# Count steps spread evenly over the relation layer's halves, and fewer stashed halves with four key buffers in the attention layer

## The chip, the core and the metric

The kernel runs as one program on one core of a Trainium2 chip. The metric is device time in microseconds, the median of a few runs. Engines are named as the profile names them: PE is TensorE's matmul, PEld its weight load, DVE is VectorE, ACT is ScalarE, POOL is GpSimd and SP is SyncE, the last used here for DMAs alone.

## What is computed

A graph of 3125 nodes with 128 features and 100000 edges sorted by destination goes through four graph layers, each followed by a residual addition and a layer norm. The first weighs neighbours by edge weight, the second has a weight matrix per edge type (8 of them, called the relation layer here), the third is two mean aggregations, the fourth is attention over the edges. Cut to the two that matter:

```python
# relation layer
H = jnp.einsum('nd,rhd->nrh', entity_emb, W)
msg = H[src, edge_type] + b[edge_type]
out = jnp.zeros_like(entity_emb).at[dst].add(msg)
x = _layernorm(x + relation, axis=-1)
# attention layer
key = (features @ W_w + W_b).reshape(n, h, f_out)
e = leaky_relu(s_dst[dst] + s_src[src] + a_b, 0.2)
m = jax.ops.segment_max(e, dst, num_segments=n)
e_exp = jnp.exp(e - m[dst])
out = segment_sum(e_exp / denom[dst] * key[src], dst)
```

## The kernel before

Nodes lie in 25 blocks of 128. Edges lie in chunks of 128, and a chunk that spans two blocks is worked twice, which makes 806 steps. A step gathers 128 rows, one for each edge, builds a 128 x 128 one-hot of the destinations and adds its product with the rows to the block's sums in PSUM (`acc`). Eight steps are a half; there are 100 halves of eight and one of six, 101 in all. Every engine runs its own list of instructions, written out by hand, and they meet at counting semaphores.

**Relation layer.** GpSimd gathers the rows of all 101 halves by indirect DMA (L565 to L572) from `rel_tab` into four buffers: two in `rows`, two in `hout`. Half `it` from the fourth on waits for TensorE's half `it - 4` (L567). VectorE builds one-hots (`prepare_half`, L861), TensorE multiplies (`half`, L1293, matmuls at L1301). Beside this the layer counts how many edges go from each source to each group of eight destinations, a table that the two mean aggregations use later. Counting goes by 792 windows, two of them to a pair. For a pair, VectorE makes five one-hots (`make_counts`, L910) and ScalarE three (L676 to L688), TensorE multiplies them into `aux` (`count_pair`, L1318, matmul L1323), and VectorE adds the result onto a stage slot (`flush_counts`, L916, L921) that SyncE stores in `count_tab` (L454 to L458). `aux` holds one pair, so TensorE waits until the pair before is flushed (L1321). The slots of one-hots are three (`PAIRS`), the stage slots six (`CSLOTS`). The order is fixed by loops: 44 bodies (`WLOOPS`) of two halves and nine pairs (`WPH`), over the halves 6 to 93. Halves 0 to 5 come before, while the windows' fields are turned by TensorE (`turn_nodes`, after halves 3 and 4) and read back by VectorE; halves 94 to 100 come after it with no counting beside them (L1042, L1348). When all 101 are done VectorE adds the residual (L1045) and the norms follow; SyncE waits for the count stores and loads the table in pieces of 3200 KB.

**Attention layer.** Once the keys are in `key_tab`, GpSimd gathers the key rows of the first 50 halves (`STASHED`), while VectorE and TensorE compute the scores (L1109 to L1141) and the running maxima (L1150 to L1164). ScalarE's queue stores each half in `stash` in DRAM (L698 to L701). Then GpSimd gathers 25 columns of `in_max` out of `prefix_tab` (L588), for which it waits until the maxima are stored; VectorE needs `in_max` before it can start the attention loop. GpSimd then gathers the other 51 halves (L592 to L597) into the two buffers of `rows`; half `i` of these waits for the product of the one two before it.

```python
for i in range(HALVES - STASHED):
    if i < 2:
        pool.wait_ge(stored[i], 16 * (STASHED // 2))
    else:
        pool.wait_ge(msg_ready, 2 * i - 3)
    keys_half(STASHED + i, i % 2)
```

The attention loop has 101 turns that take a fresh half and a stashed half by turns, 50 + 0, 51 + 1 and so on. In a turn (`attend`, L1190) VectorE makes the one-hots (L1194), reads back the destinations' values that TensorE expanded, forms the exponent (L1199 to L1208), builds the turned one-hot of the next turn (L1188), multiplies the key rows with the probabilities (L1214, which waits for the keys) and splits the probabilities in three parts. SyncE loads the destinations' row of the next turn but one and the next stash half (L516 to L531). TensorE expands and multiplies (L1514 to L1523). VectorE's loop body holds four turns.

## Time and profile before

| what | value |
|---|---|
| median of 3 runs | 3719.43 us (3713.3 to 3723.32) |
| the profiled execution's own time | 3716.82 us |
| its span, first to last instruction | 3714.7 us |
| VectorE busy | 2839.3 us, 76% of the span |
| TensorE matmul busy | 2663.1 us, 72% |
| GpSimd busy | 2215.2 us, 60% |
| ScalarE busy | 1423.5 us, 38% |
| relation layer's gathers | 1038.5 to 2105.4 us |
| attention layer's gathers | 2561.6 to 3673.2 us |
| TensorE's granted clock, mean | 0.75 |

The profile is one execution. Times are from its first instruction. A busy share is the time in which an engine has an instruction running; the pauses between a GpSimd gather and the next (0.30 us) are not in it. A row of the timeline has start, duration, engine and line, what is written and read, and in brackets the idle time of the engine before it with what ended it; "issue" means nothing that the profile shows. The chain of waits follows the work that ended last back to what released it.

### The profile page before, as it was taken

How to read it: one execution, taken by the hardware profiler on the slowest of the kernel's cores; microseconds unless marked ns; L12 is line 12 of the kernel's file. 1: busy time of each engine (PE TensorE's matmuls, PEld its weight loads, DVE VectorE, ACT ScalarE, POOL GpSimd, SP SyncE). 2: the span in 40 equal slices, each digit the busy share in tenths (PEclk: the TensorE clock that was granted, in tenths of full speed). 3: DMA queues.
4: the chain of work that ended last, by engine and by line, in shares of the span. 5: the costliest groups of instructions: out<-in, count | busy, mean ns of one | idle time of the engine just before them, and what ended most of it. 6: DMA issues, size and time to landing. Idle time of an engine off the chain costs nothing.

```text
span 3714.7 us, 74697 instructions
## 1 busy us (share of the span) xinstructions
PE 2663.1 (72%) x13590; PEld 2154.9 (58%) x13591; DVE 2839.3 (76%) x8367; ACT 1423.5 (38%) x3425; POOL 2215.2 (60%) x2263
## 2 busy tenths in 40 slices
PE   0799999989746666666666389894887712778774
PEld 0677777754334555545455368783887602777774
DVE  5899999970447888888888689207999823999998
ACT  0699999950106666666666110101000000222221
POOL 2688888840067777777767400003777777777774
PEclk6899999999866665665656679896656755777776
DMA  6233333358224444444444436353777643666563
GB/s 125 83 119 118 119 119 120 120 218 299 101 82 128 138 137 137 135 135 134 136 132 136 167 138 255 146 220 93 239 240 237 216 156 115 193 195 194 191 198 102
DMA packets 363613, 582.08 MB, mean 157 GB/s; under 512 B 63088, under 2 KB 285966, under 8 KB 357232
## 3 DMA queue, kind: packets, MB, share of 16 engines
q1 hardware_dynamic: 297736, 443.21, 35.2%
q0 software_dynamic: 53680, 109.61, 11.5%
q10 hardware_dynamic: 12144, 28.65, 2.1%
q8 instruction: 22, 0.36, 0.0%
q14 instruction: 31, 0.25, 0.0%
HBM read 368.84 MB, written 212.39 MB: 156 GB/s over the span
## 4 chain that ended last, share of the span: by engine, by line
DVE 26%; POOL 25%; PE 22%; issue 19%; DVEq 5%; DMA 1%; ACT 1%; SPq 1%; ACTq 0%; POOLq 0%
POOL arena L576 22%; DVE arena L921 6%; PE aux L1323 5%; DVE T L1062 4%; DVE arena L884 4%; PE acc L1417 4%; PE acc L1391 4%; PE acc L1402 4%; DVE arena L913 3%; DVE arena L875 2%; PE acc L1301 2%; DVE arena L877 1%; POOL hout L570 1%; PE acc L1378 1%; POOL arena L570 1%
## 5 line engine op out<-in xcount | busy, mean ns | idle before, releaser
L576 POOL DMA_INDIRECT arena<-key_tab,idx_src x808 | 820.1, 1015 | 715.7 <-DMA key_tab<-Y 458.4
L1402 PE MATMUL acc<-arena 128*128 128x200 f32 x3168 | 654.9, 348 | 32.5 <-DVE arena L884 8.7
L560 POOL TENSOR_SCALAR arena<-T,arena 128x128 f32<-128x128 f32 x594 | 562.9, 957 | 150.0 <-PE acc L1402 119.3
L570 POOL DMA_INDIRECT arena<-rel_tab,idx_rel x406 | 397.6, 979 | 375.0 <-DMA rel_tab<-T 242.1
L1402 PEld LDWEIGHTS acc<-arena 128*128 128x128 f32 x3168 | 513.3, 189 | 174.2 <-issue 117.5
L1323 PE MATMUL aux<-arena 128*128 128x200 bf16 x1584 | 314.4, 348 | 289.4 <-DVE arena L921 289.2
L570 POOL DMA_INDIRECT hout<-rel_tab,idx_rel x400 | 389.1, 973 | 145.2 <-issue 117.5
L921 DVE SCALAR_TENSOR_TENSOR arena<-arena,src_block,aux 128x200 f32<-128x200 f32 x792 | 333.1, 421 | 139.7 <-PE aux L1323 77.8
L1323 PEld LDWEIGHTS aux<-arena 128*128 128x128 bf16 x1584 | 170.1, 127 | 390.5 <-DVE arena L921 375.9
L645 ACT ACTIVATE arena<-T,arena 128x200 f32<-128x200 f32 x992 | 386.7, 446 | 0.0
L678 ACT ACTIVATE arena<-cell_no,arena 128x128 bf16<-128x128 f16 x1191 | 385.5, 386 | 0.4 <-ACT arena L688 0.2
L1459 PE MATMUL acc<-s_src,arena 128*128 128x100 f32 x1612 | 323.1, 382 | 79.3 <-DVE arena L1112 73.3
L688 ACT ACTIVATE arena<-arena,ones 128x384 bf16<-128x384 bf16 x396 | 243.3, 614 | 354.1 <-PE aux L1323 351.5
L1459 PEld LDWEIGHTS acc<-s_src,arena 128*128 128x128 f32 x1612 | 300.5, 287 | 101.8 <-DVE arena L1112 101.8
L913 DVE TENSOR_SCALAR arena<-cell_no,arena 128x200 bf16<-128x200 f16 x1588 | 337.2, 292 | 0.0
L884 DVE SCALAR_TENSOR_TENSOR arena<-arena,src_block,acc 128x200 f32<-128x200 f32 x792 | 327.0, 413 | 10.9 <-PE acc L1402 3.5
L875 DVE TENSOR_SCALAR arena<-T,arena 128x128 f32<-128x128 f32 x992 | 333.1, 354 | 0.0
L1504 PE MATMUL acc<-arena 128*128 128x128 f32 x1616 | 309.4, 369 | 30.0 <-DVE arena L1214 27.3
L1504 PEld LDWEIGHTS acc<-arena 128*128 128x128 f32 x1616 | 285.9, 274 | 39.1 <-issue 36.4
L657 ACT ACTIVATE arena<-arena,ones 128x400 f32<-128x400 f32 (+1 forms) x396 | 282.2, 713 | 61.9 <-PE acc L1402 61.9
L1301 PE MATMUL acc<-hout,arena 128*128 128x128 f32 x800 | 206.4, 413 | 62.1 <-DMA hout<-rel_tab,idx_rel 34.1
L1495 PE MATMUL aux<-node_parts,arena 128*128 x808 | 110.0, 188 | 194.7 <-DVE arena L1188 187.5
(288 smaller groups left out, 3868.0 us busy)
## 6 DMA issues: line engine op xcount, KB each, us to landing
weight_tab<-arena SPq DMA_DIRECT2D x792, 100.0 KB, 1.7
count_tab<-arena SPq DMA_DIRECT2D x792, 100.0 KB
arena<-count_tab SPq DMA_DIRECT2D x24, 3200.0 KB, 10.4
arena<-rel_rows SPq DMA_DIRECT2D x101, 512.0 KB
arena<-lo_rows SPq DMA_DIRECT2D x100, 512.0 KB, 4.5
arena<-weight_tab SPq DMA_DIRECT2D x24, 1600.0 KB, 7.5
stash<-arena ACTq DMA_DIRECT2D x50, 512.0 KB, 5.0
T<-stash SPq DMA_DIRECT2D x50, 512.0 KB, 3.7
```

The lines of the kernel that those rows point to most:

```text
L560: nc.gpsimd.tensor_scalar(hot_key[:, w % HOTS, 1, :], cell_no[:, 0:P], key_col[:, 1, w:w + 1], weight_col[:, 1, w:w + 1], ALU.is_equal, AL ...
L570: nc.gpsimd.indirect_dma_start(message[it % 4][:, k, :], None, rel_tab.rearrange("n (r f) -> (n r) f", r=R), bass.IndirectOffsetOnAxis(ap= ...
L576: nc.gpsimd.indirect_dma_start(rows[:, p, k, :], None, key_tab, bass.IndirectOffsetOnAxis(ap=idx_src[:, t:t + 1], axis=0)).then_inc(gather ...
L645: last = nc.scalar.activation(off_cell[:, s_, v, :], cell_no[:], ACT.Abs, bias=cell_col[:, chunk, ds(at, 1)], scale=-1.0)
L875: last = V.tensor_scalar(hot_key[:, u, k, :], cell_no[:, 0:P], key_col[:, k, ds(w, 1)], weight_col[:, k, ds(w, 1)], ALU.is_equal, ALU.mult)
L884: V.scalar_tensor_tensor(weight_stage[:, u, :], weight_stage[:, (u - 1) % WSLOTS, :], keep_row[:, ds(w, 1)], acc[:, u * 512:u * 512 + CW], ...
L913: last = V.tensor_scalar(hot_node[:, s_, v, :], cell_no16[:], node_col[:, v % WK, ds(w + v // WK, 1)], None, ALU.is_equal)
L921: V.scalar_tensor_tensor(count_stage[:, u + v, :], count_stage[:, (u + v - 1) % CSLOTS, :], keep_row[:, ds(w + v, 1)], aux[:, v * 256:v * ...
L1323: last = M.matmul(aux[:, v // WK * 256:v // WK * 256 + CW], hot_lo[:, i % PAIRS, v, :], hot_node[:, i % PAIRS, v, :], start=v % WK == 0, s ...
L1402: last = M.matmul(acc[:, i % WSLOTS * 512:i % WSLOTS * 512 + CW], hot_key[:, i % HOTS, k, :], key_cell[:, i % HOTS, k, :], start=k == 0, s ...
L1459: last = M.matmul(acc[:, col:col + NB * H], onehot_t[:, p, k * P:(k + 1) * P], s_src[:].rearrange("p b h -> p (b h)"), start=True, stop=True)
L1504: M.matmul(acc[:, ds(blk[k] * D, D)], onehot[:, p, k, :], msg[:, p, k, :], start=False, stop=True, skip_group_check=True)
```

## The change

Two parts. In the relation layer the count steps go over 98 halves (3 to 100) in place of 88: 49 loop bodies of two halves and eight pairs, four pairs in each half, 784 windows in place of 792; the last body is written out, with one whole half, one half of six steps and one pair behind it. The slots become four (`CPAIRS`) and the stage slots eight, which moves `hot_lo` and `off_lo` into `prefix`. The windows' fields are turned after halves 1 and 2.

In the attention layer 44 halves are stashed in place of 50. A pattern `FRESH` takes 28 of each 50 turns as fresh, evenly spread, and the halves are now taken in their own order, 0 to 100. Fresh halves have four buffers: the two of `hout` and the two of `rows`. Two of them (`AHEAD`) are gathered before `in_max`. SyncE's part is written out, and VectorE's loop has two bodies of 50 turns.

```diff
-STASHED = HALVES // 2
+TURNS = HALVES // 2
+STASHES = 22
+FRESH = [(i + 1) * (TURNS - STASHES) // TURNS > i * (TURNS - STASHES) // TURNS for i in range(TURNS)] * 2 + [True]
+FRESH_HALVES = [half for half in range(HALVES) if FRESH[half]]
+STASH_HALVES = [half for half in range(HALVES) if not FRESH[half]]
+STASHED = len(STASH_HALVES)
+AHEAD = 2
...
-WLOOPS = 44
-WPH = 9
-WN = 2 * WPH * WLOOPS
+WLOOPS = 49
+WPH = 8
+CN = 2 * WPH * WLOOPS
+WN = 792
...
+CPAIRS = 4
-CSLOTS = 6
+CSLOTS = 8
...
+        of_two = [sum(it % 4 == u for it in range(HALVES)) for u in (2, 3)]
+        fresh_keys = [(message[2], gathered[1][2], of_two[0] * 16 * HALF), (message[3], gathered[1][3], of_two[1] * 16 * HALF),
+                      (message[0], gathered[4][0], STASHES * 16 * HALF), (message[1], gathered[4][1], STASHES * 16 * HALF)]
...
+            for half in range(HALVES - 1):
+                sp.wait_ge(turned_hot_ready, half + 1)
+                if half + 2 < HALVES:
+                    rel_half(half + 2, half % 2)
+                if not FRESH[half] and STASH_HALVES.index(half) + 2 < STASHED:
+                    sp.wait_ge(msg_ready, half + 1)
+                    stash_half(STASH_HALVES.index(half) + 2, STASH_HALVES.index(half) % 2)
...
+            for n, half in enumerate(STASH_HALVES):
+                if n >= 2:
+                    pool.wait_ge(stored[n % 2], n // 2 * 16)
+                keys_half(half, rows[:, n % 2], gathered[4][n % 2])
+
+            for n, half in enumerate(FRESH_HALVES):
+                if n == AHEAD:
+                    pool.wait_ge(prefix_stored, 16)
+                    pool.wait_ge(ends_ready, 1)
+                    for b in range(NB):
+                        nc.gpsimd.indirect_dma_start(in_max[:, b, :], None, prefix_tab,
+                                                     bass.IndirectOffsetOnAxis(ap=ends_i[:, b:b + 1], axis=0)).then_inc(in_max_loaded, 16)
+                if 2 <= n < 4:
+                    pool.wait_ge(stored[n - 2], 16 * (STASHED // 2))
+                if n >= 4:
+                    pool.wait_ge(msg_ready, FRESH_HALVES[n - 4] + 1)
+                to, arrived, _ = fresh_keys[n % 4]
+                keys_half(half, to, arrived)
...
+            def count_windows(j, halves):
                 for i in range(WPH):
-                    for h in range(2):
-                        if i == (2, 6)[h]:
-                            prepare_half(1, j * 2 + (2 * WFIRST + 1 + h), (1 + h) % 2, HALF)
+                    if i % (WPH // 2) == 1 and i // (WPH // 2) < halves:
+                        h = i // (WPH // 2)
+                        prepare_half(1, j * 2 + (WFIRST + 1 + h), (WFIRST + 1 + h) % 2, HALF if halves == 2 else REST)
                     w = j * (2 * WPH) + 2 * i
-                    make_counts(w + 2, (i + 1) % PAIRS)
+                    make_counts(w + 2, (i + 1) % CPAIRS)
...
+            with dve.Fori(0, WLOOPS - 1) as j:
+                count_windows(j, 2)
+            count_windows(WLOOPS - 1, 1)
...
+            with dve.Fori(0, 2) as j:
+                for i in range(TURNS):
+                    n = sum(FRESH[0:i]) if FRESH[i] else i - sum(FRESH[0:i])
+                    if FRESH[i]:
+                        keys, arrived, until = fresh_keys[n % 4]
+                        landed = j * ((TURNS - STASHES) // 4 * 16 * HALF) + (until + (n // 4 + 1) * 16 * HALF)
+                    else:
+                        keys, arrived, landed = stash_rows[:, n % 2], stash_in[n % 2], j * (STASHES // 2 * 16) + (n // 2 + 1) * 16
+                    attend(j * TURNS + i, i % 2, arrived, landed, keys, more=j * (TURNS // 2) + (i + 1) // 2)
...
                 half(0, 0, 0, HALF)
                 half(1, 0, 1, HALF)
+                turn_nodes(0, 3)
                 half(2, 0, 2, HALF)
-                half(3, 0, 3, HALF)
-                turn_nodes(0, 3)
-                half(4, 1, 0, HALF)
                 turn_nodes(3, NODE_ROUNDS)
-                half(5, 1, 1, HALF)
...
+                def half_with_pairs(j, h, n):
+                    def between(k):
+                        if k % 2:
+                            count_pair(j * (2 * WPH) + (h * (WPH // 2) + k // 2), h * (WPH // 2) + k // 2)
+
+                    it = WFIRST + h
+                    half(j * 4 + it, j + it // 4, it % 4, n, between)
+
                 with pe.Fori(0, WLOOPS // 2) as j:
                     for h in range(4):
-                        def between(k):
...
+                        half_with_pairs(j, h, HALF)
+                half_with_pairs(WLOOPS // 2, 0, HALF)
+                half_with_pairs(WLOOPS // 2, 1, REST)
+                for k in range(REST // 2, WPH // 2):
+                    count_pair(WLOOPS // 2 * (2 * WPH) + WPH // 2 + k, WPH // 2 + k)
```

## Rows read from the trace of the kernel before

**Rows 1.** The page, chain that ended last, shares of the span by line.

```profile
POOL arena L576 22%; DVE arena L921 6%; PE aux L1323 5%; DVE T L1062 4%; DVE arena L884 4%; PE acc L1417 4%; PE acc L1391 4%; PE acc L1402 4%; DVE arena L913 3%; DVE arena L875 2%; PE acc L1301 2%; DVE arena L877 1%; POOL hout L570 1%; PE acc L1378 1%; POOL arena L570 1%
```

**Rows 2.** Busy time by stretch; stretches are counting part and attention loop.

```profile
core 0: us, PE busy (x) PEld busy (x) DVE busy (x) ACT busy (x) POOL busy (x), PEclk, DMA share, GB/s
...
1516.92:2058.10 541.18, 347.40 (x1707) 270.02 (x1705) 464.19 (x1787) 339.35 (x905) 385.96 (x403) 0.61 0.47 134
...
3127.09:3674.70 547.61, 433.75 (x3200) 392.05 (x3200) 497.56 (x1715) 151.99 (x304) 415.64 (x402) 0.74 0.59 188
```

**Rows 3.** Who waited for whom, GpSimd: us in total, times, longest us.

```profile
POOL arena L576 <- issue: 257.3, 807, 2.9
...
POOL hout L570 <- PE acc L1301: 27.6, 16, 3.0
POOL arena L570 <- PE acc L1301: 13.7, 14, 2.4
```

**Rows 4.** GpSimd's groups, in the attention loop and from 1089.3 to 2104.

```profile
L576 POOL DMA_INDIRECT arena<-key_tab,idx_src x408 | 424.1, 1040 | 129.6 <-issue 129.6
...
L570 POOL DMA_INDIRECT hout<-rel_tab,idx_rel x384 | 371.4, 967 | 140.3 <-issue 112.7 <-PE acc L1301 27.6
```

**Rows 5.** Timeline of GpSimd, first gathers of halves 4, 46 and 100.

```profile
1089.31 0.94 POOL L570 DMA_INDIRECT arena<-rel_tab,idx_rel  x1 [0.30 <-issue]
...
1517.35 0.98 POOL L570 DMA_INDIRECT hout<-rel_tab,idx_rel  x1 [0.73 <-PE acc L1301]
...
2096.04 0.94 POOL L570 DMA_INDIRECT arena<-rel_tab,idx_rel  x1 [0.30 <-issue]
```

**Rows 6.** Timeline of VectorE, flushes of three pairs in a row.

```profile
1135.73 0.98 DVE L921 SCALAR_TENSOR_TENSOR arena<-arena,src_block,aux 128x200 f32<-128x200 f32 x2 [0.25 <-PE aux L1323]
...
1138.90 0.97 DVE L921 SCALAR_TENSOR_TENSOR arena<-arena,src_block,aux 128x200 f32<-128x200 f32 x2
...
1141.01 0.98 DVE L921 SCALAR_TENSOR_TENSOR arena<-arena,src_block,aux 128x200 f32<-128x200 f32 x2 [0.25 <-PE aux L1323]
```

**Rows 7.** Line L921: duration ns min/median/max, first and last start us.

```profile
L921 DVE SCALAR_TENSOR_TENSOR arena<-arena,src_block,aux x792: 401/422/424, 1123.4 to 2070.3; 128x200 f32<-128x200 f32 x198
```

**Rows 8.** The chain in order of time, end of the relation layer.

```profile
2102.28 3.13 DMA arena<-rel_tab,idx_rel
2105.65 2.94 PE acc L1301 x12
2108.61 3.50 DVE Y L1045
```

**Rows 9.** Timeline of GpSimd in the attention layer.

```profile
2561.59 1.28 POOL L576 DMA_INDIRECT arena<-key_tab,idx_src  x1 [458.36 <-DMA key_tab<-Y]
...
2712.51 0.94 POOL L576 DMA_INDIRECT arena<-key_tab,idx_src  x1 [2.94 <-issue]
...
3045.58 0.94 POOL L576 DMA_INDIRECT arena<-key_tab,idx_src  x1 [0.30 <-issue]
...
3085.53 0.95 POOL L589 DMA_INDIRECT in_max<-prefix_tab,ends_i  x1 [0.30 <-issue]
...
3116.76 0.94 POOL L576 DMA_INDIRECT arena<-key_tab,idx_src  x1 [0.30 <-issue]
```

**Rows 10.** Timeline of VectorE, its first instruction after in_max.

```profile
3118.27 0.26 DVE L1168 TENSOR_TENSOR in_max<-in_max,has 128x100 f32<-128x100 f32 x1 [103.72 <-DMA in_max<-prefix_tab,ends_i]
```

**Rows 11.** DMA issues: KB, median us from issue to landing.

```profile
prefix_tab<-arena SPq DMA_DIRECT2D x1, 1612.0 KB, 5.9
```

**Rows 12.** Who waited for whom, VectorE from 3116 on: us, times, longest.

```profile
DVE arena L1194 <- issue: 10.9, 24, 0.5
DVE arena L1214 <- DMA arena<-key_tab,idx_src: 7.9, 9, 2.4
```

**Rows 13.** Timeline of VectorE and GpSimd at the multiplication L1229.

```profile
3123.69 3.48 DVE L1229 TENSOR_TENSOR Y<-Y,p_self 128x3200 f32<-128x3200 f32 x1
...
3124.28 3.71 POOL L576 DMA_INDIRECT arena<-key_tab,idx_src  x1 [0.30 <-issue]
```

**Rows 14.** The chain in order of time, end of the attention loop.

```profile
3669.18 3.97 DMA arena<-key_tab,idx_src
```

More of the change, by code:

```diff
@@ L340, in gnn_kernel @@
             "nodes_hot lo_off lo_hot counts_added counts_flushed group_counted group_reduced degrees_known")
-        counts_stored = [sem(f"counts_stored{u}") for u in range(PAIRS)]
+        counts_stored = [sem(f"counts_stored{u}") for u in range(CPAIRS)]
         counts_loaded = [sem(f"counts_loaded{u}") for u in range(ABUFS)]
@@ L451, in _ @@
                     sp.dma_start(rel_tab[ds((i * GB + k) * P, P), :], h_slot[k]).then_inc(products_stored[k], 16)
-            for u in range(PAIRS):
+            for u in range(CPAIRS):
                 sp.nop().then_inc(counts_stored[u], 32)
@@ L580, in _ @@
             pool.wait_ge(table_stored[4], 16 * GROUPS)
-            for half in range(STASHED):
-                if half >= 2:
-                    pool.wait_ge(stored[half % 2], half // 2 * 16)
-                keys_half(half, half % 2)
-            pool.wait_ge(prefix_stored, 16)
-            pool.wait_ge(ends_ready, 1)
-            for b in range(NB):
-                nc.gpsimd.indirect_dma_start(in_max[:, b, :], None, prefix_tab,
-                                             bass.IndirectOffsetOnAxis(ap=ends_i[:, b:b + 1], axis=0)).then_inc(in_max_loaded, 16)
@@ L916, in flush_counts @@
             def flush_counts(w, pair, u, stores):
[L917 removed]
+                dve.wait_ge(counts_added, pair + (CPAIRS + 1))
                 dve.wait_ge(counts_stored[u // 2], stores)
@@ L1188, in turned_hot, with attend @@
                 V.tensor_scalar(hot_t[:, p, :], rel_bc[:, p, :], iota_part[:, 0:1], None, ALU.is_equal).then_inc(turned_hot_ready, 1)
-            def attend(turn, half, p, arrived, count, keys, more=None):
+            def attend(turn, p, arrived, count, keys, more=None):
                 dve.wait_ge(half_done[4], turn + 1)
@@ L1230, in _ @@
                             p_self[:].rearrange("p b h -> p (b h)")[:, :, None].to_broadcast([P, NB * H, D // H]), ALU.mult)
[L1231 to L1235 removed]
+            with dve.Fori(0, 2) as j:
[7 more added lines that the diff above has]
+                    attend(j * TURNS + i, i % 2, arrived, landed, keys, more=j * (TURNS // 2) + (i + 1) // 2)
+            keys, arrived, until = fresh_keys[(len(FRESH_HALVES) - 1) % 4]
+            attend(2 * TURNS, 0, arrived, until + ((len(FRESH_HALVES) - 1) // 4 + 1) * 16 * HALF, keys)
             dve.wait_ge(half_done[4], 2 + HALVES)
@@ L1512, in _ @@
             pe.nop().then_inc(expanded, 1)
-            expand(0, blocks(STASHED), 0)
-            with pe.Fori(0, STASHED) as j:
-                ahead, now = blocks(j), blocks(j + STASHED)
+            expand(0, blocks(0), 0)
+            with pe.Fori(0, TURNS) as j:
+                ahead, now = blocks(j * 2 + 1), blocks(j * 2)
                 pe.wait_ge(dest_vals_read, j * 2 + 1)
@@ L1518, in _ @@
                 attend(j * 2, now, 0)
-                ahead, now = blocks(j + (STASHED + 1)), blocks(j)
+                ahead, now = blocks(j * 2 + 2), blocks(j * 2 + 1)
                 pe.wait_ge(dest_vals_read, j * 2 + 2)
```

94 lines of the change are left out of this document (26 added, 68 removed).

## The prediction

> **What bounds the kernel now.** The change touches two layers. I read the chain of waits first, then the busy time by stage, then GpSimd's waits, then single instructions at the borders.
>
> The chain of waits puts 22% of the span on L576, GpSimd's gathers of key rows, and has no other line above 6% [rows 1]. VectorE is the busier engine by stage, with 464.19 of 541.18 us in the counting part of the relation layer and 497.56 of 547.61 us in the attention loop [rows 2]. A gather keeps GpSimd for about 0.95 us and the next begins 0.30 us later, so a half of eight costs at least 8 x 1.25 = 10.0 us of GpSimd, and GpSimd's busy share leaves those pauses out. It is fuller than the share says.
>
> GpSimd's waits tell the layers apart [rows 3]. In the relation layer it waited 27.6 + 13.7 = 41.3 us for TensorE (L1301), 30 times. In the attention layer the 807 gathers after the first waited for no engine; their 257.3 us are 807 x 0.30 = 242 plus 15 of a few long pauses. The mean gather took 967 ns in the relation layer and 1040 ns in the attention loop [rows 4].
>
> **Relation layer.** GpSimd began half 4 at 1089.31 and half 46 at 1517.35, 42 halves at 10.19 us, without a wait; from there it has to wait for its buffers, up to 3.0 us at a time [rows 3], until half 100 at 2096.04 [rows 5]. What it waits for is the count chain: TensorE makes a pair of windows in aux, VectorE flushes it and makes the next pair's one-hots. One pair to the next is 2.11 us (1138.90 to 1141.01), and 3.17 us where the four one-hots of a half are built between (1135.73 to 1138.90) [rows 6]. The 792 flushes run from 1123.4 to 2070.3 [rows 7], so nine pairs and two preparations take 946.9 / 395.5 x 9 = 21.55 us, 10.77 us a half against GpSimd's 10.19. After the last flush seven halves are left without count work, and the end hangs on the gathers: the last one, at 2102.28, takes 3.13 us to landing, six matmuls take 2.94 us and L1045 starts at 2108.61 [rows 8].
>
> The change takes one pair out of each loop body: 21.55 - 2.11 = 19.44 us, 9.72 us a half. That is less than 10.19, so GpSimd becomes the bound and its waits go. It keeps its 0.30 us pauses: 41.3 - 30 x 0.30 = 32.3 us is what can go. Halves 3 to 5 and 94 to 100 now have count work beside them; the 22 ns by which the mean gather [rows 4] exceeds the undisturbed 0.945 us make 8 x 0.022 x 10 = 1.8 us. Half 100 starts at 2096.04 - 32.3 + 1.8 = 2065.5.
>
> What is late next is the tail, where cover is lost. Half 99 lands when half 100 has started plus 3.13 - 0.95 - 0.30 = 1.9, at 2067.4. Its first two matmuls (0.49 each, 2.94 / 6), the first pair's matmuls (0.9, an estimate from 2.11 less the flush of 0.98 [rows 6] and its hand-over) and three steps of 2.11 + 3.17 + 2.11 end at 2076.7. Half 100 has landed by then (2065.5 + 5 x 1.25 + 3.13 = 2074.9). It starts 0.5 later, does 1.0 + 0.9 and three more steps of 2.11 (three pairs in the half, the fourth behind it), to 2085.4, and VectorE, in order, flushes (0.25 + 0.98) before L1045, at 2086.7. So this layer gives 2108.6 - 2086.7 = 22 us: 30.5 from the gathers, less 8.5 of counts that stood in front of the tail before. Four fewer pairs cost nothing separately. SyncE's stores of the last counts and its waits on counts_stored move behind the last flush; the 3.2 MB loads are first used after the normalizations and the projection that follow L1045, which cover them. Bounds: 30.5 if the tail hides the counts, 0 if the chain stays the bound. The fourth slot, the eight stage slots and the moved buffers only let ScalarE and SyncE run further ahead; TensorE waits on VectorE here, not on those, so I cost them at nothing. Turning the fields after half 1 instead of half 3 starts the counts earlier, which only helps the chain keep up.
>
> **Attention layer.** GpSimd issues 400 gathers for the stash, 25 of in_max and 408 for the loop; the change makes it 352 + 16, then 25, then 440. The sum, 833, stays. Stash half 46 started at 3045.58, in_max at 3085.53 and the loop's first gather at 3116.76 [rows 9]. In_max now starts where half 46 did, 39.95 us earlier, and so does VectorE's loop. prefix_tab is stored by then: VectorE's wait for in_max, 103.72 us up to 3118.27 [rows 10], began at 3014.6 when the prefix was ready, and the store lands in 5.9 us [rows 11].
>
> But GpSimd never waited, so the four halves that it leaves out ahead of the loop it does in the loop. Before, 51 halves from 3116.76 to 3670.2 took 553.4 us, 10.85 each: 51 x 9.99 = 509.5 and 43.9 of excess. After, 55 halves start at 3076.8. If the excess belongs to VectorE's instructions, whose number is the same, the end is 3076.8 + 549.5 + 43.9 = 3670.2, no change. If it goes with GpSimd's own time, 55 x 10.85 = 596.8 ends at 3673.6, 3.4 later. If the gathers ran at the relation layer's 967 ns (10.18 a half, plus 5 for the long pauses), it would be 3641.7, 28.5 earlier. I take 0: excess follows VectorE's work. The plainest case is the multiplication L1229, 3.48 us from 3123.69, beside which a gather took 3.71 us [rows 13].
>
> VectorE's loop can be faster: 547.61 us for 101 turns [rows 2] less 10.9 of loop issue and 7.9 of waiting for keys [rows 12] is 5.24 us a turn, 529 us. It gets 3674.7 - (3127.1 - 40.0) = 587.6. So about 58 us of new waiting appear at L1214, and the start that is 40 us earlier is given back. Fresh half n waits for the turn that used half n - 4; at the start GpSimd reaches its fifth fresh half at 3076.8 + 2 x 10.85 = 3098.5, and turn 1 ends at 3087.1 + 2 x 5.24 = 3097.6, so the four buffers hold. The last turn is still a fresh half that waits for the last gather (3669.18, 3.97 to landing [rows 14]). Six stash stores and loads fewer were not waited for. SyncE's list keeps the old order of waits (hot row, next row, product, stash row), so a late product delays no row that is needed before it.
>
> VectorE's turns are now written out 50 to a loop body instead of four. Straight code isn't free on this chip: GpSimd's written-out gathers show a pause of 2.94 us at 2712.51 where 0.30 is the rule [rows 9]. VectorE has the 58 us to hide such pauses. The Trainium skill, Runtime: NRT & Kernel Launch, "Instruction fetch mechanics", calls sequential fetch hidden and taken branches costly; by it the loop body would save the 10.9 us of loop issue, and the end would still be GpSimd's. It would leave the third rival below no chance; the row of 2.94 us keeps it one.
>
> **Sum.** -22 + 0 on a profiled execution of 3716.8 us (span 3714.7) is 3695. The median of the three runs shown, 3719.4, is 2.6 above that execution; against it the forecast is 3697.
>
> **Rivals.**
> 1. *The count chain stays the bound.* Counts begin near 1097 (half 3 has landed and the fields are turned). If a half takes 10.3 us instead of 9.72, the flushes end at 1097 + 98 x 10.3 = 2106 and the gain is gone: 3716 to 3719. For it: TensorE must wait at each half for its rows and reload eight block numbers, and one pair has 2.11 us already. Against: 1.0 + 0.9 + 7.4 = 9.3 us from landing to the last pair leaves 0.9.
> 2. *The attention layer gains.* With VectorE idle a tenth of the loop the gathers meet it less, and half or all of the 28.5 us come: 3668 to 3683. If GpSimd isn't the bound at all, the 40 us come too: 3657. Against: it had no wait in 807.
> 3. *VectorE's straight code is the bound, slower.* If each pause were 2.9 us and came so often that the turn rose from 5.24 to 5.82 us, the 58 us would be used up. For slower by over 11 us it must also eat the 22: 6.15 us a turn, 0.91 of pauses, 2.9 us at every third turn; then 3731. GpSimd's own pauses stand 112 gathers apart; at some 30 VectorE instructions a turn one in four turns (0.7) would give 3709, which is why this counts.
> 4. *The order doesn't do what it says*: the first fresh halves wait for stored stashes or early turns. That costs GpSimd at most a half, 10 us: 3707.
>
> Chances: forecast 0.60, first rival 0.14, second 0.14, third 0.07 (0.05 of it slower by over 0.3%), fourth 0.05. 0.3%, 11 us, is about what a measurement of this kernel can tell from no change. Faster by more needs under 3708: the forecast, the second rival and some of the fourth, 0.79; within, 0.16; slower, 0.05. The range 3672 to 3714 reaches over the forecast's own (3686 to 3706) to most of rivals 1, 2 and 4.
>
> **What the changed profile would show.** Right: no or hardly any wait of L570 for L1301; half 100's gathers from about 2065; the last flush just ahead of L1045 near 2087, 2 us behind the last matmul of a half; in_max 40 us earlier against the layer's first key gather; L576 still without waits, its 1108 us from first gather to last unchanged within 5; L1214 waiting 50 to 60 us for keys. Wrong: L570 still waiting for TensorE; a layer from first key gather to last that is over 10 us shorter; VectorE pauses "issue" of 2 us and more in the loop with GpSimd waiting for its product.

## The result, and the profile after

The median went from 3720.07 us (3713.3 to 3723.32) to 3680.14 us (3678.37 to 3681.18), four runs each: a ratio of 0.9895, with a 95% interval of 0.9877 to 0.9912. The forecast was 3697, in a range of 3672 to 3714. The profiled execution took 3681.07 us with a span of 3679.2, against 3716.82 and 3714.7: 35.5 less in the span, where the medians differ by 39.9. The four single runs of before scatter over 10 us.

The span cut at the starts of four instructions that both kernels have gives where the 35.5 went. Line numbers moved with the change: L570, L576, L921, L1045 and L1214 are now L577, L583, L929, L1053 and L1222.

| stretch | before | after | difference | forecast |
|---|---|---|---|---|
| start to first relation gather | 1038.5 | 1039.7 | +1.2 | 0 |
| first relation gather to residual addition | 1070.1 | 1041.5 | -28.6 | -22 |
| residual addition to first key gather | 453.0 | 454.5 | +1.5 | 0 |
| first key gather to last | 1107.6 | 1096.3 | -11.3 | 0 |
| last gather to end of span | 45.6 | 47.3 | +1.7 | 0 |

**Relation layer.** First the waits of GpSimd in the kernel after (us in total, times, longest us):

```profile
POOL arena L577 <- issue: 117.7, 386, 0.3
POOL hout L577 <- issue: 116.8, 383, 0.3
...
POOL arena L577 <- PE acc L1315: 5.8, 19, 0.3
POOL hout L577 <- PE acc L1315: 5.2, 17, 0.3
```

In 36 places TensorE's half came last, but none took more than the 0.3 us that GpSimd pauses anyway. Before it was up to 3.0 [rows 3]. The busy time of the same stretch as in [rows 2], and a stretch of the attention loop:

```profile
core 0: us, PE busy (x) PEld busy (x) DVE busy (x) ACT busy (x) POOL busy (x), PEclk, DMA share, GB/s
1516.92:2058.10 541.18, 366.41 (x1714) 290.30 (x1715) 445.35 (x1708) 318.01 (x854) 410.95 (x428) 0.55 0.47 133
3087.00:3637.00 550.00, 410.07 (x3072) 371.67 (x3072) 475.24 (x1633) 144.53 (x289) 419.45 (x416) 0.75 0.56 178
```

In the counting part GpSimd issues 428 gathers where it issued 403, and VectorE works 445 us in place of 464. In the attention loop VectorE works 475 us of 550, where it worked 498 of 548. Half 100, and the end of VectorE's list for the layer:

```profile
2062.66 0.94 POOL L577 DMA_INDIRECT arena<-rel_tab,idx_rel  x1 [0.30 <-issue]
```

```profile
2075.18 0.88 DVE L929 SCALAR_TENSOR_TENSOR arena<-arena,src_block,aux 128x200 f32<-128x200 f32 x2 [0.54 <-PE aux L1337]
...
2077.07 0.88 DVE L929 SCALAR_TENSOR_TENSOR arena<-arena,src_block,aux 128x200 f32<-128x200 f32 x2
...
2078.76 0.88 DVE L929 SCALAR_TENSOR_TENSOR arena<-arena,src_block,aux 128x200 f32<-128x200 f32 x2
...
2080.44 0.88 DVE L929 SCALAR_TENSOR_TENSOR arena<-arena,src_block,aux 128x200 f32<-128x200 f32 x2
2081.23 3.48 DVE L1053 TENSOR_TENSOR Y<-T,acc 128x3200 f32<-128x3200 f32 x1
```

Half 100 starts 33.4 us earlier than in [rows 5], and the residual addition follows the last flush with nothing between, as forecast. The tail from half 100 to it is 18.6 us: more than the 12.6 of before, less than the 21.2 forecast. The last flushes stand 1.89 and 1.69 us apart, not 2.11 as in the loop [rows 6]. The last body is written out, and its flushes take 0.88 us where the loop's take 0.98; the matmuls of the last two pairs besides ran at a granted clock of 1.00, four of them in 0.50 us, where four took 0.83 to 0.87 before that at 0.50 (1.00 is the 2.4 GHz level, 0.50 the 1.2 GHz level).

**Attention layer.** GpSimd's timeline: first key gather, the longest pause, in_max and the loop's first gather.

```profile
2535.69 1.29 POOL L583 DMA_INDIRECT arena<-key_tab,idx_src  x1 [465.69 <-DMA key_tab<-Y]
...
2686.58 0.94 POOL L583 DMA_INDIRECT arena<-key_tab,idx_src  x1 [2.86 <-issue]
...
3020.96 0.94 POOL L598 DMA_INDIRECT in_max<-prefix_tab,ends_i  x1 [0.30 <-issue]
...
3052.16 0.94 POOL L583 DMA_INDIRECT arena<-key_tab,idx_src  x1 [0.30 <-issue]
```

Its groups from there to the last gather, as in [rows 4]:

```profile
L583 POOL DMA_INDIRECT arena<-key_tab,idx_src x224 | 228.3, 1019 | 68.3 <-issue 68.3
L583 POOL DMA_INDIRECT hout<-key_tab,idx_src x216 | 218.7, 1013 | 65.8 <-issue 65.8
```

And VectorE's waits from 3050 on:

```profile
DVE in_max L1176 <- DMA in_max<-prefix_tab,ends_i: 63.6, 1, 63.6
DVE arena L1222 <- DMA hout<-key_tab,idx_src: 22.1, 9, 7.2
DVE arena L1222 <- DMA arena<-key_tab,idx_src: 18.8, 9, 4.2
...
DVE arena L1202 <- issue: 3.0, 1, 3.0
```

In_max comes 485.3 us after the layer's first gather, 38.7 earlier than the 523.9 of before, and the wait for it is 63.6 us where it was 103.72 [rows 10]. Nearly all of that is given back as waits for keys, 40.9 us in 18 of the 101 turns. But the layer's gathers themselves end 11.3 us sooner. Two things in GpSimd's rows give it. The gathers take less over the undisturbed 0.945 us: in the loop 408 had 38.6 us of such excess (1040 ns in the mean), 440 now have 31.2 (1019 and 1013 ns), while the stash part went from 17.9 to 19.2, so -6.1 in all. And of six pauses of 1.6 to 2.9 us three are gone, the three of the loop; the pauses' excess over 0.30 went from 11.5 to 6.2 us, -5.3. Before, the three of the loop stood 112 gathers apart:

```profile
3271.40 1.08 POOL L576 DMA_INDIRECT arena<-key_tab,idx_src  x1 [2.07 <-issue]
...
3423.07 1.05 POOL L576 DMA_INDIRECT arena<-key_tab,idx_src  x1 [2.10 <-issue]
...
3574.46 1.13 POOL L576 DMA_INDIRECT arena<-key_tab,idx_src  x1 [2.02 <-issue]
```

The chain at the end shows what the layer hangs on, the last gather and then one turn, as in [rows 14]:

```profile
3631.97 4.34 DMA hout<-key_tab,idx_src
3636.40 1.44 DVE arena L1222 x4
3637.85 0.24 issue
3638.09 3.39 PE acc L1518 x16
```

### The profile page after: what moved, and what is told of

Read it like the earlier page. It is cut to its first block, busy times and chain, and to the rows that moved or that the text cites. A ratio compares the mean times of both kernels' runs of the same rounds, so it can differ in the third digit from the quotient of the medians.

```text
span 3679.2 us, 73925 instructions
## 1 busy us (share of the span) xinstructions
PE 2660.6 (72%) x13574; PEld 2155.0 (59%) x13575; DVE 2835.3 (77%) x8339; ACT 1412.9 (38%) x3409; POOL 2207.1 (60%) x2263
## 4 chain that ended last, share of the span: by engine, by line
POOL 35%; DVE 20%; issue 19%; PE 18%; DVEq 3%; DMA 3%; ACT 1%; SPq 1%; ACTq 0%; POOLq 0%
POOL arena L583 16%; POOL arena L577 6%; POOL hout L583 6%; POOL hout L577 6%; DVE T L1070 4%; DVE arena L892 4%; PE acc L1431 4%; PE acc L1405 4%; PE acc L1416 3%; DVE arena L883 2%; PE acc L1315 2%; PE aux L1337 2%; DVE arena L929 2%; DVE arena L885 2%; DVE arena L921 1%
## 5 line engine op out<-in xcount | busy, mean ns | idle before, releaser
L583 POOL DMA_INDIRECT arena<-key_tab,idx_src x576 | 580.2, 1007 | 647.1 <-DMA key_tab<-Y 465.7
L577 POOL DMA_INDIRECT arena<-rel_tab,idx_rel x406 | 398.1, 981 | 365.6 <-DMA rel_tab<-T 242.1
L1337 PE MATMUL aux<-arena 128*128 128x200 bf16 x1568 | 321.9, 357 | 244.9 <-DVE arena L929 242.1
L577 POOL DMA_INDIRECT hout<-rel_tab,idx_rel x400 | 386.7, 967 | 122.0 <-issue 116.8
L929 DVE SCALAR_TENSOR_TENSOR arena<-arena,src_block,aux 128x200 f32<-128x200 f32 x784 | 329.9, 421 | 166.1 <-PE aux L1337 105.9
L1337 PEld LDWEIGHTS aux<-arena 128*128 128x128 bf16 x1568 | 179.8, 132 | 341.8 <-DVE arena L929 318.9
L1473 PE MATMUL acc<-s_src,arena 128*128 128x100 f32 x1612 | 306.9, 368 | 95.6 <-DVE arena L1120 90.3
L1473 PEld LDWEIGHTS acc<-s_src,arena 128*128 128x128 f32 x1612 | 285.0, 274 | 117.4 <-DVE arena L1120 117.4
L1518 PE MATMUL acc<-arena 128*128 128x128 f32 x1616 | 305.3, 366 | 61.8 <-DVE arena L1222 59.9
L921 DVE TENSOR_SCALAR arena<-cell_no,arena 128x200 bf16<-128x200 f16 x1572 | 340.8, 296 | 0.0
L583 POOL DMA_INDIRECT hout<-key_tab,idx_src x232 | 233.8, 1008 | 70.7 <-issue 70.7
L1315 PE MATMUL acc<-arena 128*128 128x128 f32 x812 | 217.0, 420 | 64.0 <-DMA arena<-rel_tab,idx_rel 61.7
```

The costliest lines, as they stand in the source:

```text
L577: nc.gpsimd.indirect_dma_start(message[it % 4][:, k, :], None, rel_tab.rearrange("n (r f) -> (n r) f", r=R), bass.IndirectOffsetOnAxis(ap= ...
L583: nc.gpsimd.indirect_dma_start(to[:, k, :], None, key_tab, bass.IndirectOffsetOnAxis(ap=idx_src[:, t:t + 1], axis=0)).then_inc(arrived, 16)
L929: V.scalar_tensor_tensor(count_stage[:, u + v, :], count_stage[:, (u + v - 1) % CSLOTS, :], keep_row[:, ds(w + v, 1)], aux[:, v * 256:v * ...
L1337: last = M.matmul(aux[:, v // WK * 256:v // WK * 256 + CW], hot_lo[:, i % CPAIRS, v, :], hot_node[:, i % CPAIRS, v, :], start=v % WK == 0, ...
L1473: last = M.matmul(acc[:, col:col + NB * H], onehot_t[:, p, k * P:(k + 1) * P], s_src[:].rearrange("p b h -> p (b h)"), start=True, stop=True)
L1518: M.matmul(acc[:, ds(blk[k] * D, D)], onehot[:, p, k, :], msg[:, p, k, :], start=False, stop=True, skip_group_check=True)
```

## The experiments

Ratios are to the kernel before on the same chip, with 95% intervals. Diffs are against the changed kernel unless said otherwise. The kernel before took 3719.13 us beside the first four experiments, 3718.23 beside the next four and 3716.02 beside the last four, against 3720.07 in the result, so a difference of a few us from the changed kernel's 3680.14 is not clear of scatter.

### The two parts alone

The first takes the constants, loops and buffers of the counting from the change and leaves the attention layer as it was; the second is the other half.

```diff
-WLOOPS = 44
-WPH = 9
+WLOOPS = 49
+WPH = 8
...
-CSLOTS = 6
+CSLOTS = 8
```

> Only the relation layer's part of the change; the attention layer is that of before. The changed kernel's trace puts L1045's successor 27.4 us earlier (2108.61 to 2081.23) and its attention layer, first key gather to last gather, 11.3 us shorter (1107.6 to 1096.3). Theory A, the two parts add up because each layer is bound by GpSimd's own list of gathers: 3720 - 27 = 3693 (ratio 0.9927), with the attention layer at 1107.6 +- 2. Rival B, the attention layer's 11 us are owed to how the relation layer ends: 3682, attention layer near 1096.

Measured: 3695.29 us, 0.9936 (0.9923 to 0.9950). First relation gather to residual addition 1042.0 us; attention layer 1107.6, as before, with a mean of 1032 ns in the loop (35.3 us of excess, where the same code had 38.6 in the kernel before) and its three pauses of 2.0 us in place.

```diff
-STASHED = HALVES // 2
+STASHES = 22
...
+AHEAD = 2
```

> Only the attention layer's part. Theory A: 3720 - 11 = 3709 (0.9970), attention layer 1096 +- 3 from first key gather to last gather, the three pauses of 2 us in the loop gone and 60 to 75 ns of excess for a gather in it. Rival B: 3720, attention layer 1107. My forecast on record gave this part 0 us; if it was right and the 11 us are chance, this reads 0.999 to 1.001.

Measured: 3709.68 us, 0.9975 (0.9966 to 0.9984). GpSimd still waits for TensorE in the relation layer, 38.7 us in 24 places, some 31.5 beyond its pauses; attention layer 1098.3, mean 1022 ns in the loop and no pause in it over 0.6 us. So the parts add up within the scatter: 23.8 and 9.5 us under the 3719.13 taken beside them, together 33.3, against 39.9 for both (35.5 in the span).

### More or fewer halves in the stash

```diff
-STASHES = 22
+STASHES = 26
```

> The changed kernel with 52 halves stashed in place of 44 (STASHES 26), 49 fresh. GpSimd's sum of gathers is the same. The loop starts 80 us later than in the changed kernel (8 halves of 10 us). Theory A, the end is GpSimd's as long as VectorE has time: it needs about 101 x 5.24 = 529 us and now gets 590 - 80 = 510, so VectorE becomes the bound and the kernel is about 20 us slower than the changed one: 3700 (against before 0.9947), and GpSimd waits for msg_ready. Rival C, VectorE's loop is the bound in the changed kernel already: 80 us slower, 3760.

Measured: 3720.03 us, 1.0010 (1.0001 to 1.0019), 40 more than the changed kernel and twice what was expected. The loop starts 81.3 us later. VectorE's wait for in_max grows, and there is none for keys:

```profile
DVE in_max L1176 <- DMA in_max<-prefix_tab,ends_i: 146.0, 1, 146.0
```

From the first product of the loop to the last is 528.9 us, which is what VectorE needs at least; 4.5 of it is one pause at L1202 behind turn 50, where its first body of 50 turns ends (the profile names TensorE for it, and the changed kernel has it as 2.96 us of "issue"). The changed kernel takes 570.6, from 3065.8 to 3636.4. So the slack is 41.7 us and not 58, and 81.3 - 41.7 = 39.6 is the time lost.

```diff
-STASHES = 22
+STASHES = 18
```

> The changed kernel with 36 halves stashed (STASHES 18), 65 fresh. The loop would start 80 us earlier, but the running maxima are ready only at about 3009 to 3015 in the changed kernel's time, and in_max waits for their store: GpSimd reaches in_max at about 2941, idles some 55 us until the store has landed, and that idle time is lost. Theory A: 3680 + 55 = 3735 (1.004). Rival C, VectorE bound: faster by the earlier start, 3660. Rival D, the idle time is made up by fewer collisions: 3700.

Measured: 3742.48 us, 1.0063 (1.0049 to 1.0077), 62 more than the changed kernel, 54.5 in the span. With eight halves fewer GpSimd comes to in_max before the maxima are stored:

```profile
POOL in_max L598 <- DMA prefix_tab<-arena: 60.4, 1, 60.4
```

In_max and all the gathers behind it come 60.4 us later on GpSimd's list. The runs reach from 3735.53 to 3744.31; the profiled one was the fastest, at the 3735 expected. Why the others take up to 9 us more stays open. The other end of the choice is set as well: eight halves are some 80 us of GpSimd and 60.4 of them became a gap, so the gap begins about two halves below 44.

### Work added to VectorE beside the counts

One-hots that nobody reads, one in every other pair and two in every pair:

```diff
+                if s_ % 2 == 0:
+                    for v in range(1):
+                        V.tensor_scalar(spare[:, s_, v, :], cell_no16[:], node_col[:, v, ds(w, 1)], None, ALU.is_equal)
```

> The changed kernel with one more VectorE one-hot (128 x 200, about 0.18 us) for every second pair of windows, written to spare space. It adds 0.36 us of VectorE to a half of the relation layer, 35 us in all. Theory A, GpSimd is the bound there at 10.15 us a half and the count chain needs 9.7: it is covered, +0 to +3 us. Rival C, the count chain sets the pace: +35 us.

Measured: 3681.62 us, 0.9908 (0.9891 to 0.9924); within 1.5 us of the changed kernel, and with an interval that overlaps its own.

```diff
+                if True:
+                    for v in range(2):
+                        V.tensor_scalar(spare[:, s_, v, :], cell_no16[:], node_col[:, v, ds(w, 1)], None, ALU.is_equal)
```

> Two more such one-hots for every pair: 1.44 us a half, 141 us in all. Theory A: the chain needs 9.7 + 1.4 = 11.1 us a half, over GpSimd's 10.15, and becomes the bound: about 98 x 0.95 = 93 us less the slack at the start, so +80 to +93, and GpSimd waits for TensorE again. Rival C: +141.

Measured: 3695.46 us, 0.9940 (0.9923 to 0.9956). Covered in part: 15 us more, where 80 to 93 were expected. VectorE's timeline in this kernel:

```profile
1700.73 0.98 DVE L934 SCALAR_TENSOR_TENSOR arena<-arena,src_block,aux 128x200 f32<-128x200 f32 x2 [0.20 <-issue]
...
1704.25 0.97 DVE L934 SCALAR_TENSOR_TENSOR arena<-arena,src_block,aux 128x200 f32<-128x200 f32 x2
...
1706.41 0.97 DVE L934 SCALAR_TENSOR_TENSOR arena<-arena,src_block,aux 128x200 f32<-128x200 f32 x2
```

A plain pair takes 2.15 to 2.16 us where it took 2.11, though VectorE has two more one-hots in it; the pair with the half's preparation takes 3.52 where it took 3.16. The wait for `aux` tells why. Changed kernel, then this one:

```profile
DVE arena L929 <- PE aux L1337: 105.9, 230, 1.9
```

```profile
DVE arena L934 <- PE aux L1342: 3.4, 8, 1.1
```

VectorE had been waiting a quarter of a microsecond in a plain pair, for matmuls that can start only when the one `aux` has been flushed. Its busy time rose by 118 us and its wait for `aux` fell by 102.5, so most of the added work went into that wait. The step is 0.85 of matmuls, 0.98 of flush and the hand-overs, and VectorE's own work lay beside that. So the step of 2.11 was not VectorE's work, and adding to VectorE shows in the pairs with a preparation alone. The loop body is 20.51 us, 10.25 a half, just over GpSimd's 10.15; the layer takes 1056.2 us in place of 1041.5. GpSimd was held up in only 4 places, 1.2 us: its half 100 starts at 2064.33, and the counts that lag behind it make a tail of 30.8 us in place of 18.6.

### Two fresh buffers in place of four

```diff
-                if 2 <= n < 4:
-                    pool.wait_ge(stored[n - 2], 16 * (STASHED // 2))
-                if n >= 4:
-                    pool.wait_ge(msg_ready, FRESH_HALVES[n - 4] + 1)
-                to, arrived, _ = fresh_keys[n % 4]
+                if n >= 2:
+                    pool.wait_ge(msg_ready, FRESH_HALVES[n - 2] + 1)
+                to, arrived, _ = fresh_keys[n % 2]
```

> The changed kernel with two buffers (those of hout) for fresh halves in place of four; everything else as changed, but a fresh half now waits for the product of the fresh half two before it. Fresh halves stand 1 or 2 turns apart, so GpSimd can run only some 3.5 turns, 18.7 us, ahead, less than two halves of 10.3. Theory A, four buffers are needed for GpSimd to run without a stop while VectorE waits for it: when VectorE uses half n at once GpSimd has just ended n, and n + 1 needs the buffer of n - 1, long free, so no wait is needed either: +0 to +3 us. Only in the first 10 turns, when VectorE is late, GpSimd waits, up to 10 us that are lost at the end. So +5, at most +12. Rival E, the end of the three 2 us pauses in the loop is owed to the four buffers: the pauses are back, +5 more.

Measured: 3706.38 us, 0.9969 (0.9959 to 0.9979), 26 more than the changed kernel; 5 to 12 were expected. GpSimd's timeline:

```profile
3070.90 0.94 POOL L583 DMA_INDIRECT hout<-key_tab,idx_src  x1 [20.89 <-DVE arena L1220]
...
3221.28 1.22 POOL L583 DMA_INDIRECT hout<-key_tab,idx_src  x1 [1.91 <-issue]
...
3372.37 0.94 POOL L583 DMA_INDIRECT hout<-key_tab,idx_src  x1 [1.94 <-issue]
...
3522.58 0.94 POOL L583 DMA_INDIRECT hout<-key_tab,idx_src  x1 [3.03 <-issue]
```

Two of the fresh halves are gathered ahead of in_max and fill both buffers, so the next must wait for VectorE's first turns: one wait of 20.89 us, which the expectation had at no more than 10. And the three pauses are back, 112 gathers apart, with 6.0 us of excess; 20.6 and 6.0 are the 26. So the pauses of the loop were gone because of the four buffers.

### Before, with VectorE's loop written out 20 turns to a body

The edit is against the kernel before; halves, buffers and order stay.

```diff
-            with dve.Fori(0, STASHED // 2) as j:
-                for s in range(2):
...
+            with dve.Fori(0, STASHED // 10) as j:
+                for i in range(10):
+                    s, n = i % 2, i // 2
```

> The kernel before, with VectorE's attention loop written out as 5 bodies of 20 turns in place of 25 of 4; order, buffers and SyncE unchanged. Theory P, the gain in the attention layer comes from VectorE's loop issue and its fixed rhythm against GpSimd (85 to 95 ns of excess for a gather before, 60 to 75 after): 3720 - 5 to 3720 - 11. Rival Q, it comes from the order, the buffers and the earlier start, which leave VectorE idle in between: no change, 0.999 to 1.001.

Measured: 3719.87 us, 1.0005 (0.9995 to 1.0014): no gain. Yet the gathers' excess in the loop fell, from 38.6 to 30.8 us, about as much as in the changed kernel. What VectorE did shows why nothing came of it:

```profile
3240.38 1.43 DVE L1194 TENSOR_TENSOR arena<-iota_row,rel_col 128x256 f32<-128x256 f32 x4 [4.35 <-PE acc L1509]
...
3349.78 1.43 DVE L1194 TENSOR_TENSOR arena<-iota_row,rel_col 128x256 f32<-128x256 f32 x4 [4.17 <-PE acc L1509]
...
3459.24 1.43 DVE L1194 TENSOR_TENSOR arena<-iota_row,rel_col 128x256 f32<-128x256 f32 x4 [4.09 <-PE acc L1509]
...
3568.90 1.43 DVE L1194 TENSOR_TENSOR arena<-iota_row,rel_col 128x256 f32<-128x256 f32 x4 [4.29 <-issue]
```

These pauses stand behind turns 20, 40, 60 and 80, wherever the body of 20 turns jumps back to its start. TensorE is named in three of them, but the product that L1194 waits for, that of two turns before, had ended before the pause began (at 3232.98 in the first). Each has one packet of the instruction queue (q14) in it; where the body of four turns jumped back, the pause was 0.45 us. So four long jumps cost 16.9 us where 24 short ones had cost 10.9, and VectorE takes 546.1 us from first product to last where it took 542.4. GpSimd's timeline:

```profile
3271.16 1.01 POOL L576 DMA_INDIRECT arena<-key_tab,idx_src  x1 [3.08 <-issue]
...
3423.15 0.94 POOL L576 DMA_INDIRECT arena<-key_tab,idx_src  x1 [4.12 <-issue]
...
3573.89 0.94 POOL L576 DMA_INDIRECT arena<-key_tab,idx_src  x1 [4.68 <-DVE arena L1214]
```

GpSimd's pauses stay and are longer, and the last wait is for VectorE. That engine has no slack in this kernel, and from the last gather to the end of the span there are 52.3 us (45.6 before). So the shorter gathers go with the written-out body of VectorE, and the vanished pauses with four buffers. In the two kernels whose body has four turns the loop's gathers took 1040 and 1032 ns in the mean, in the twelve with a longer body 1014 to 1023. That a gain of GpSimd's needs VectorE's earlier start to become time is argued from this run: here VectorE was the bound.

### What holds a gather up

Eighty instructions on VectorE that nobody reads, while it waits for in_max and GpSimd gathers the last of the stash. In the one kernel additions of two inputs, in the other multiplications of one:

```diff
+            for _ in range(80):
+                then(V.tensor_tensor(part("msg")[:, 0:256], zeros[:, 0:256], zeros[:, 256:512], ALU.add))
```

```diff
+            for _ in range(80):
+                then(V.tensor_scalar(part("msg")[:, 0:512], zeros[:, 0:512], 1.0, None, ALU.mult))
```

> The changed kernel with 80 additional VectorE instructions ahead of its wait for in_max, a stretch in which it has nothing to do: additions of two tiles in SBUF, 128 x 256 f32, about 0.4 us each. They are off VectorE's critical path and stand beside some 30 of GpSimd's gathers, which take 0.945 us there. Theory P, instructions with two inputs in SBUF hold up a gather: the mean there rises by 80 to 200 ns, 3 to 6 us in all, and in_max is that much later. Rival R, a gather is held up by any VectorE work: this run and the next (one input) rise alike.

> The same with 80 multiplications of one SBUF tile by a constant, 128 x 512 f32, of about the same duration (L1188's 1024 columns take 0.75 us). Theory P: gathers beside them stay within 10 ns of 0.945 us, as beside L1112 in the scoring part, and in_max isn't later. Rival R: they rise as in the run before. Rival S, the one-input f32 instructions are the ones that hold it up: they rise here and not there.

One run each: 3688.94 and 3687.38 us, too few for a statement on the time. The added groups:

```profile
L1175 DVE TENSOR_TENSOR arena<-zeros 128x256 f32<-128x256 f32 x80 | 34.0, 425 | 2.8
```

```profile
L1175 DVE TENSOR_SCALAR arena<-zeros 128x512 f32<-128x512 f32 x80 | 38.5, 482 | 2.8
```

and GpSimd beside the additions, then beside the multiplications:

```profile
2994.89 1.07 POOL L583 DMA_INDIRECT arena<-key_tab,idx_src  x1 [0.30 <-issue]
2996.27 1.07 POOL L583 DMA_INDIRECT arena<-key_tab,idx_src  x1 [0.30 <-issue]
```

```profile
2994.07 1.04 POOL L583 DMA_INDIRECT arena<-key_tab,idx_src  x1 [0.30 <-issue]
2995.41 0.94 POOL L583 DMA_INDIRECT arena<-key_tab,idx_src  x1 [0.30 <-issue]
2996.66 1.04 POOL L583 DMA_INDIRECT arena<-key_tab,idx_src  x1 [0.30 <-issue]
2998.00 0.94 POOL L583 DMA_INDIRECT arena<-key_tab,idx_src  x1 [0.30 <-issue]
```

Beside the additions 25 gathers in a row took 1066 to 1079 ns (the one ahead of them 1147), some 128 over the 945 of a free one. Beside the multiplications 31 gathers took 944 or 1037 by turns, 992 in the mean. Both kinds of instruction hold a gather up, the two-input one nearly three times as much. None of the three theories had that as it stood. Longer two-input instructions do more: in the changed kernel the four gathers beside the four scans of L1171, 1.90 us each, took 1.57 to 1.63 us. What it says of the change: the excess depends on which instruction a gather meets and when, not on the number of VectorE's instructions alone.

The Trainium skill, SBUF — State Buffer, "SBUF: two separate sides", describes the port pair that VectorE and GpSimd share as an exclusive lock, taken by a two-port instruction of VectorE, or by one with two inputs in SBUF against a GpSimd operation that reads SBUF. The row of 3.71 us beside the multiplication L1229 [rows 13] agrees. The additions here agree in kind, but a gather loses 128 ns beside additions of 425 ns each, less than one of them whole. A one-input instruction holds GpSimd up by that rule only in a two-port mode, and then blocks it. Whether the multiplications ran in such a mode no run here shows; measured is 92 ns at every second gather, far from the whole 482 ns of one.

### Two slots in place of four

```diff
-CPAIRS = 4
+CPAIRS = 2
...
-CSLOTS = 8
+CSLOTS = 4
...
-                    act.wait_ge(lo_hot, j * WPH + (i + 1))
+                    act.wait_ge(lo_hot, j * WPH + (i + 2))
```

> The changed kernel with two slots of count one-hots and four stage slots (CPAIRS 2, CSLOTS 4) in place of four and eight; ScalarE's wait for its own last result is one later, since a slot is reused sooner. The forecast costed the additional slots at nothing. Theory A: 3680 to 3683, flush to flush 2.11 us as before. Rival H, the slots let the chain keep up: ScalarE's one-hots come late for TensorE, the step grows to 2.3 or more, the chain (9.7 + 4 x 0.2 = 10.5 us a half) passes GpSimd's 10.15 and the kernel gains 30 us or more.

Measured: 3685.39 us, 0.9918 (0.9903 to 0.9932). The pair step is 2.12 us (2.11), the layer to the residual addition 1044.1 (1041.5). The profiled execution was the fastest of the five, at 3679.33. The median is 5.2 us above the changed kernel's and the ratio 0.23 points, with intervals that overlap: what the slots are worth, from nothing to some 8 us, isn't resolved. They are not what lets the chain keep up, which would have cost 30 us or more; the forecast had them at nothing.

### Four buffers for the stash too

Stashed halves go through all four buffers as the fresh ones do, each with a semaphore for its stores.

```diff
-                if n >= 2:
-                    pool.wait_ge(stored[n % 2], n // 2 * 16)
-                keys_half(half, rows[:, n % 2], gathered[4][n % 2])
+                if n >= 4:
+                    pool.wait_ge(stored[n % 4], had[n % 4] + n // 4 * 16)
+                keys_half(half, stash_keys[n % 4][0], stash_keys[n % 4][1])
```

> The changed kernel with four buffers (hout and rows) in the stash phase too, where it has two. The pauses of about 2 us have come after gathers 112, 224 and 336 of every run of gathers that alternates between two buffers (before, relation only, two buffers, 20 turns) and in no run over four (relation layer, changed loop). Theory F, they belong to the alternation of two buffers: the three pauses of the stash phase (2.9, 2.6, 1.6; excess 6.1 us) go, the layer from first to last key gather takes 1090, the kernel 3674 (6 us under the changed one, 0.9875 against before). Rival G, they belong to the stash phase or to the position: they stay, 3680.

Measured: 3677.12 us, 0.9897 (0.9879 to 0.9916), span 3673.9. GpSimd's waits:

```profile
POOL hout L586 <- issue: 124.0, 407, 0.3
POOL arena L586 <- issue: 121.9, 400, 0.3
```

No pause among 807 is longer than 0.3 us, and the attention layer's gathers take 1089.8 us, 6.5 less than in the changed kernel, whose pauses had 6.2 of excess. The trace shows the pauses gone; the time (3 us in the median, intervals that overlap) can't be told from the changed kernel.

## Why the prediction was right, and where it was not

**The number.** The measured 3680 lies in the range given, 3672 to 3714, but below the forecast's own 3686 to 3706, and where the second rival was put, 3668 to 3683. It is the sum of a right step that was sized too small and of a gain where the forecast had none; the range was wide enough for both.

**The relation layer was right in mechanism, and its size was off.** The count chain kept up with GpSimd, the waits went, half 100 started at 2062.66 (2065.5 forecast), the last flush ended at the residual addition, and that step alone, made by itself, gave 23.8 us. The layer gave 28.6 where 22 stood in the sum. The part up to half 100 is 34.5 shorter, counted from the first gather, where 30.5 was forecast: idle time 32.6 less, as the 32.3 said, and 2.0 less for the gathers, where 1.8 more had been added for count work beside more halves. The tail is 6.0 longer, where 8.5 was forecast: the last pairs took 1.69 to 1.89 us and not 2.11, a price read from the loop, at the lower clock, and used for a body without a loop whose end ran at the higher one. Both misses go the same way.

**The first rival had a larger margin against it than it was given.** The forecast left the chain 0.9 us of room in a half. Two more one-hots in every pair, which should have overrun it by far, cost 15 us in all. The step of 2.11 was taken for VectorE's time; it was the round through the single `aux`.

**The step of the attention layer's zero failed.** The forecast held for in_max's 40 us (38.7) and for their return as waits for keys, but "excess follows VectorE's work" did not hold for the gathers' own time. First gather to last is 11.3 us shorter, and over 10 was the mark set for wrong. That is 0.8 of the second rival's smaller case, half of 28.5. It isn't what that rival named, an idle VectorE: the excess fell as much in the kernel before with a written-out body and a VectorE without slack. The change brought 6.1 us by shorter gathers and 5.3 by pauses that four buffers don't have. Of the 6.1 some 3 may be chance: the excess of one and the same loop was 38.6 us in the kernel before and 35.3 where the relation layer alone was changed. The forecast had the pauses in its rows, as part of the cost of straight code, and didn't ask whether they hung on the buffers.

**The slack was 42 us and not 58.** Between the same ends, first product to last, the kernel before has 542.4 us; less 10.9 of loop issue and 7.9 of waiting for keys VectorE needs 523.6, and a start 40 us earlier would have given it 582.4. That is the forecast's 58, on a stretch 5 us shorter. Measured are 570.6, 11.8 less, nearly all of it the faster gathers, and a need of 528.9, 5.3 more, of which 4.5 is the pause at the jump between the two bodies. The forecast had taken the loop's 10.9 us out and put nothing in for that jump. The kernel with 52 stashed halves made it a cost: 40 in place of 20.

**Straight code on VectorE was cheap, as the forecast took it; what costs is a jump back over a long body.** The changed kernel has one pause of 2.96 us at L1202, behind turn 50, where its first body ends, and none inside the bodies. The 10.9 us of loop issue at L1194 [rows 12], 24 jumps of 0.45 us over four turns, are gone. The Trainium skill, Runtime: NRT & Kernel Launch, "Instruction fetch mechanics", says that sequential fetch is mostly hidden and that a taken branch out of the window costs a fetch; the traces agree, with jumps over 20 or 50 turns at 2.9 to 4.5 us and a packet of the instruction queue in each of six such pauses (one in the changed kernel, one with 52 stashed halves, four with 20 turns). The third rival needed 0.58 us a turn and had 0.03. With 20 turns to a body in the kernel before, four such pauses made 16.9 us, and there VectorE had no slack to hide them.

**The order** made no wait of its own: no gather of a key waited for an engine. The stash's two ends bound it, 36 halves with a gap of 60.4 us ahead of in_max, 52 with a VectorE that starts too late.

Two things stay open. Why a pause comes at every 112th gather where halves alternate between two buffers, and not with four, was not found; no fetch of instructions stands at those times. And why the gathers meet VectorE's instructions at a lower price when its body is written out is only argued: the two lists then meet at other phases.

## What to carry to other kernels

Where one engine is paced by a chain, ask which resource closes the chain before pricing it by the busiest engine's work: here the round through a single accumulator set 2.11 us, and a quarter of a microsecond of VectorE in each pair was free. Where work moves between stages of an engine that never waits, the gain comes back unless the engine itself gets faster, so read its pauses and the excess of each instruction, and try which buffer scheme they belong to. A tail is priced from code of its own kind and at its own clock; a written-out body's step is shorter than the loop's. Writing a loop out pays only if few jumps are left: 24 short ones cost 10.9 us, four long ones 16.9, one long one 3.0.

## What the runs showed of the hardware

GpSimd's indirect gathers of 128 rows cost 0.945 us and a pause of 0.30. With two alternating buffers there was one pause of 1.6 to 4.1 us in every 112 gathers; with four there was none in 440 of the changed kernel's loop, and none in 807 where the stash had four as well. A gather beside two-input additions of 0.43 us is 128 ns longer, beside one-input multiplications of 0.48 us 92 ns longer every second time; beside a two-input scan of 1.90 us it takes 1.57 to 1.63 us, and beside a two-input multiplication of 3.48 us 3.71 us [rows 13]. VectorE's jump back to the start of its loop body cost 0.45 us over four turns and 2.9 to 4.5 us over 20 or 50 turns.
